# Bias products over 128 rows ahead of the group product in the first block of an eight-core hybrid kernel

## The chip, the cores and the metric

The kernel runs on the eight cores of one Trainium2 chip. Each core computes one of the eight images of the batch; the cores share nothing and don't talk to each other. The metric is the device time of the slowest core, in microseconds (us), as the median of several executions. TensorE (PE in the profile, PEld for its weight loads), VectorE (DVE), ScalarE (ACT) and GpSimd (POOL) each run their own program; SyncE (SP) issues the DMAs. They wait for each other through semaphores. TensorE's clock has two levels here, 2.4 and 1.2 GHz; the profile shows the level as granted clock, 1.00 and 0.50.

## The reference, cut to what matters

```python
x = _L0_conv_ref(x, ...)          # attention over 256 positions, gamma * out + x
x = x + _L1_conv_ref(_gn(x), ...) # group norm over groups of 4 channels, then 8-head attention
# inside _L1_conv_ref:
qkv = jnp.einsum('bchw,oc->bohw', x, W_qkv) + b_qkv[None, :, None, None]
# then: self-attention, mixture of 8 experts (2 kept), windowed attention, second mixture
```

One image is 128 channels by 256 positions, so one core works on one tile of 128 partitions and 256 columns, in float32. The change lies between the first block (`_L0_conv_ref`) and the query, key and value projection of the second (`_gn`, then `qkv`): the group norm needs mean and variance of each group of four channels, and the projection adds the bias `b_qkv` to each of its 384 outputs.

## The kernel before

Every engine's program is written out by hand in one `build` function, with one block per engine; each has the order of its own instructions, and nothing is scheduled by a planner. The 256 positions are two tiles of 128, counted by `t` (`NT` is 2, and `T(t)` are the columns of a tile). PSUM has eight banks.

The stretch that the change touches runs like this.

- SP issues the input DMAs in one queue: `wbc`, `wd`, `l1w`, the bias row `bqkv` (L258), `l2w`, `l3w`, the two large expert weights and the rest. ACT issues the image `xs`.
- POOL makes constants: `table_in`, `ones`, `ident` (L274), `groups4` (a 128 by 128 matrix that averages over groups of four), and zeroes pads (L288 and on).
- PE starts with ten products whose result nobody reads. The helper `drive(place, bank)` (L363) issues `DRIVE[place]` such products of bfloat16 zeros, 128 rows by 256 columns; here they are called idle products. They stand at some thirty places of the kernel.
- First block: PE multiplies the two small projections (L370), the scores (L394) and the values (L373); DVE takes negative maxima, scales the values by gamma into `d_s` (L947), inverts the row sums (L949) and copies the first turned tile of exponentials `ET0` (L952). In the loop over `t` the order is: values 0, reciprocal 0, copy of the turned tile, values 1, reciprocal 1. PE's output products (`outputs_l0`, L387) wait for both values (`s_ds`) and for the turned tiles.
- DVE adds the residual into `R_C` (L957, L958; `s_r0` counts the two tiles), takes the moments of each channel into `gmv` (L960 to L963, releasing `s_mm`), and then zeroes a part of the key tile `Kp` (L964).
- Meanwhile PE issues the bias product for the first tile's queries and keys (L413), the start of the group product with the small constant of the variance (L414), three idle products (`l0_stats`), waits for `s_mm`, multiplies `groups4` by `gmv` (L417, the group product), and goes on with the bias product for the second tile's queries and keys (L418), the two for the values (L420) and twelve idle products (`l0_norm`). The bias products are `ones[0:1, :]` times one row of `bqkv`: they contract over one row, and start the sums in PSUM to which the projections are added.
- DVE waits for the group product, takes mean and reciprocal root in a dozen tiny steps (L966 to L242), and writes the normalised image `XN_C0` (L971).
- PE projects it (L429 for queries and keys, L431 for values); ACT and DVE split the result for the heads, and the attention of the second block follows (L524, L450 and on).

The bank of the second bias product (L418) is bank 2, which the output products of the second tile use before it; the bank of the first (L413) is bank 1.

Of the kernel before, what the change touches and what calls it, by code (L numbers as in the profile page):

```python
# [16 lines left out]
F32 = mybir.dt.float32  # L17
# [8 lines left out]
P = 128  # L26
N = 256
NT = N // P
HEADS, HD = 8, 16
SLOT = 64  # L30
# [12 lines left out]
QK_BANKS, V_BANK, V3_BANK = {1: (1, 2), 3: (3, 4)}, 6, 7  # L43
# [5 lines left out]
RSQRT_P, RSQRT_Q, RSQRT_R, RSQRT_S = 3.07464311, 2.76640812, 0.65471816, 0.89713888  # L49

DRIVE = {
# [27 lines left out]
def build(nc, A, out):  # L79
    with ExitStack() as ctx:  # L80
        def sb(name, shape, dt=F32):
            return ctx.enter_context(nc.sbuf_tensor(name, shape, dt))

        def sem(name):
            return ctx.enter_context(nc.semaphore(name))

        bank = [ctx.enter_context(nc.psum_tensor(f"bank{k}", [P, 512], F32)) for k in range(8)]


        ident, ones, groups4 = sb("ident", [P, P]), sb("ones", [P, P]), sb("groups4", [P, P])  # L90
# [12 lines left out]
        wbc = sb("wbc", [P, P])  # L103
        wd = sb("wd", [P, P + 1])
        WdT, gamma = wd[:, 0:P], wd[:, P:P + 1]
        l1w, bqkv = sb("l1w", [P, 4 * P + 1]), sb("bqkv", [1, 3 * P])
        Wqkv1, Wp1, bp = l1w[:, 0:3 * P], l1w[:, 3 * P:4 * P], l1w[:, 4 * P:4 * P + 1]
        l2w = sb("l2w", [P, FT + 2 * EXPERTS])
        b1, Wg, b2T = l2w[:, 0:FT], l2w[:, FT:FT + EXPERTS], l2w[:, FT + EXPERTS:FT + 2 * EXPERTS]
# [9 lines left out]
        def of_experts(w):  # L119
# [23 lines left out]
        Qs, Kp = sb("Qs", [P, BLOCKS, N], F32R), sb("Kp", [P, HEADS, N], F32R)  # L143
# [42 lines left out]

        s_x, s_wb, s_wd, s_bqkv, s_l1w, s_l2w, s_W1, s_W2, s_l3w, s_exw, s_out = (sem("in_" + n) for n in (
            "x", "wbc", "wd", "qkv_bias", "l1", "l2", "W1", "W2", "l3", "experts", "stored"))
        s_drive, s_table = sem("drive_ready"), sem("table_loads")
        s_ident, s_groups, s_zero, s_kzero, s_consts, s_rope, s_picks = (sem(n) for n in (  # L190
            "ident", "groups4", "pads_zeroed", "key_pads_zeroed", "constants", "rope_weighted", "picks"))
        link_v, link_p = sem("vector_steps"), sem("pool_steps")
# [4 lines left out]
        s_r0, s_rb, s_mm, s_gm, s_xn0 = (sem("l0_" + n) for n in ("r", "r_biased", "moments", "group_moments", "xn"))  # L197
# [25 lines left out]
        T = lambda t: slice(t * P, (t + 1) * P)  # L223
# [28 lines left out]
        with nc.Block() as block:  # L252
            @block.sync
            def _(sp):
                sp.dma_start(wbc[:, :], A["wbc"]).then_inc(s_wb, 16)
                sp.dma_start(wd[:, :], A["wd"]).then_inc(s_wd, 16)
                sp.dma_start(l1w[:, :], A["l1w"]).then_inc(s_l1w, 16)
                sp.dma_start(bqkv[:, :], A["bqkv"]).then_inc(s_bqkv, 16)  # L258
                sp.dma_start(l2w[:, :], A["l2w"]).then_inc(s_l2w, 16)
                sp.dma_start(l3w[:, :], A["l3w"]).then_inc(s_l3w, 16)  # L260
                sp.dma_start(W1[:, :, :], A["W1"]).then_inc(s_W1, 16)
                sp.dma_start(W2[:, :, :], A["W2"]).then_inc(s_W2, 16)
                sp.dma_start(exw[:, :], A["exw"]).then_inc(s_exw, 16)
                sp.dma_start(Sdown[:, :], A["Sdown"]).then_inc(s_exw, 16)
                sp.wait_ge(s_ov, 1)
                sp.dma_start(out, out_s[:, :]).then_inc(s_out, 16)
                sp.wait_ge(s_out, 16)

            @block.gpsimd
            def _(pool):  # L270
                link = Chain(pool, link_p)
                nc.gpsimd.memset(table_in[:, :], 0.0).then_inc(s_table, 1)
                link(nc.gpsimd.memset(ones[:, :], 1.0))
                nc.gpsimd.affine_select(out=ident[:, :], in_=ones[:, :], compare_op=ALU.is_equal, fill=0.0,  # L274
                                        base=0, pattern=[[-1, P]], channel_multiplier=1).then_inc(s_ident, 1)
# [83 lines left out]
            def _(pe):  # L359
                def drive(place, b):  # L360

                    for _ in range(DRIVE[place]):
                        nc.tensor.matmul(bank[b][:, 0:N], drive_in[:, 0:P], drive_in[:, :], start=True, stop=True)  # L363
# [46 lines left out]

                pe.wait_ge(s_groups, 3)
                pe.wait_ge(s_bqkv, 16)
                nc.tensor.matmul(bank[QK_BANKS[1][0]][:, 0:2 * P], ones[0:1, :], bqkv[:, 0:2 * P], start=True, stop=False)  # L413
                nc.tensor.matmul(bank[0][:, 0:2], ones[0:1, :], eps_row[:, :], start=True, stop=False)  # L414
                drive("l0_stats", 5)
                pe.wait_ge(s_mm, 1)
                nc.tensor.matmul(bank[0][:, 0:2], groups4[:, :], gmv[:, :], start=False, stop=True).then_inc(s_gm, 1)  # L417
                nc.tensor.matmul(bank[QK_BANKS[1][1]][:, 0:2 * P], ones[0:1, :], bqkv[:, 0:2 * P], start=True, stop=False)  # L418
                for t in range(NT):
                    nc.tensor.matmul(bank[V_BANK][:, T(t)], ones[0:1, :], bqkv[:, 2 * P:3 * P], start=(t == 0), stop=False)  # L420
                drive("l0_norm", 5)

                def project(L, xn_c, W):
# [191 lines left out]
                for t in range(NT):  # L615
                    for kt in range(NT):
                        ins = nc.tensor.matmul(bank[6 + t][:, 0:P], E2[:, kt, T(t)], XN_T[0][:, kt, :],
                                               start=(kt == 0), stop=(kt == NT - 1))
# [29 lines left out]
                for i, (x, w) in enumerate(((XN_C[1], Wg_hi), (XN_C[1], Wg_lo), (XN_lo[1], Wg_hi))):  # L648
# [4 lines left out]
                    for t in range(NT):  # L653
                        ins = nc.tensor.matmul(bank[6][:, t * EXPERTS:(t + 1) * EXPERTS], x[:, T(t)], w[:, :],
                                               start=(t == 0 and i == 0), stop=(t == NT - 1 and i == 2), skip_group_check=True)
# [60 lines left out]
                for i, (x, w) in enumerate(((XN_C[3], router_hi), (XN_C[3], router_lo), (XN_lo[3], router_hi))):  # L716
# [3 lines left out]
                    for t in range(NT):  # L720
                        ins = nc.tensor.matmul(bank[4][:, t * EXPERTS:(t + 1) * EXPERTS], x[:, T(t)], w,
                                               start=(t == 0 and i == 0), stop=(t == NT - 1 and i == 2), skip_group_check=True)
# [3 lines left out]
                for e, (w, w_lo, done) in enumerate(((Sgate, Sgate_lo, s_G), (Sup, Sup_lo, s_Up))):  # L726
                    for i, (part, x) in enumerate(((w, XN_C[3]), (w_lo, XN_C[3]), (w, XN_lo[3]))):
                        ins = nc.tensor.matmul(bank[5][0:EH, e * N:(e + 1) * N], part, x[:, :], start=(e == 0 and i == 0),
                                               stop=(e == 1 and i == 2), skip_group_check=True)
# [20 lines left out]
                for n in range(2):  # L750
                    for e in range(2):
                        pe.wait_ge(s_c, 2 * n + e + 2)
                        ins = nc.tensor.matmul(bank[3][:, 0:N], Wdown[:, T(2 * n + e)], c_s[:, n, e * N:(e + 1) * N],  # L753
                                               start=False, stop=(n == 1 and e == 1), skip_group_check=True)
# [170 lines left out]
            def _(dve):  # L925
# [19 lines left out]
                for t in range(NT):  # L945
                    dve.wait_ge(s_d, t + 1)
                    nc.vector.tensor_scalar(d_s[:, t, :], bank[2 - t][:, T(t)], gamma, None, ALU.mult).then_inc(s_ds, 1)  # L947
                    dve.wait_ge(s_E0, t + 1)
                    nc.vector.reciprocal(rinv0[:, t:t + 1], rowsum0[:, t:t + 1]).then_inc(s_ri0, 1)  # L949
                    if t == 0:  # L950
                        dve.wait_ge(s_ET0, 1)
                        nc.vector.tensor_copy(ET0[:, :, T(0)], bank[5][:, 0:N].rearrange("p (k n) -> p k n", k=NT)).then_inc(s_ET0v, 1)  # L952
# [8 lines left out]
                link(ins)  # L961
                link(nc.vector.bn_aggr(gmv[:, :], gstats[:, :, :].rearrange("p t s -> p (t s)")))
                nc.vector.scalar_tensor_tensor(gmv[:, 1:2], gmv[:, 0:1], gmv[:, 0:1], gmv[:, 1:2], ALU.mult, ALU.add).then_inc(s_mm, 1)  # L963
                nc.vector.memset(Kp[0:SLOT, 1:HEADS:2, :].bitcast(F32), 0.0).then_inc(s_kzero, 1)  # L964
                dve.wait_ge(s_gm, 1)
                nc.vector.tensor_copy(gm[:, 0:1], bank[0][:, 0:1])  # L966
                link(nc.vector.tensor_scalar(gv[:, 0:1], bank[0][:, 0:1], bank[0][:, 0:1], 0.5, ALU.mult, ALU.mult))
# [1 line left out]
                for step in rsqrt_steps(1):  # L969
                    link(step())  # L970
                nc.vector.tensor_scalar(XN_C0[:, :], R_C[:, :], gm[:, 0:1], rstd[:, 0:1], ALU.subtract, ALU.mult).then_inc(s_xn0, 1)  # L971

                def rest_of_W1(chunks):

                    for c in chunks:
                        dve.wait_ge(s_w1h, c + 1)
                        nc.vector.tensor_tensor(W1_lo[:, FPC * c:FPC * (c + 1), :], W1[:, FPC * c:FPC * (c + 1), :],  # L977
                                                W1_hi[:, FPC * c:FPC * (c + 1), :], ALU.subtract).then_inc(s_w1l, 1)
# [267 lines left out]
```

## Time and profile before

| what | value |
|---|---|
| time, median of 3 runs (lowest, highest) | 114.39 us (114.09, 115.76) |
| the profiled execution's own time | 114.57 us |
| span of its slowest core (core 5) | 112.8 us |
| spans of the eight cores, 0 to 7 | 111.3, 111.6, 111.6, 110.3, 112.6, 112.8, 112.6, 111.6 us |
| mean granted clock of TensorE, cores 0 to 7 | 0.985, 0.999, 1.000, 1.000, 0.964, 0.964, 0.965, 0.985 |
| PE busy, core 5 | 101.0 us, 90% of the span |
| DVE, ACT, POOL busy, core 5 | 79.5, 60.0, 33.5 us |

A span runs from the first to the last instruction of a core. The execution's time is that of the slowest core and some time around its span. The cores run the same program on different images, so two cores of one execution can be laid side by side: what differs is when their inputs landed and which clock TensorE was granted.

### The profile page before, as it was taken

What the parts mean: (1) busy time and instruction counts of PE and PEld (TensorE: products, weight loads), DVE (VectorE), ACT (ScalarE), POOL (GpSimd) and SP (SyncE); (2) the same over time, 40 slices, a digit from 0 to 9 for tenths busy, and PEclk for the clock granted to TensorE, in tenths of its full rate; (3) what the DMA queues carried; (4) which work ended last, traced back from release to release, by engine and by line L of the source; (5) the groups of instructions that cost most, each with busy time, mean ns of one, the idle gap of its engine ahead of it and who ended that gap; (6) DMA issues with size and microseconds to landing.
All of it is one profiled execution on the core that took longest, in us unless ns stands there. A gap on an engine that the chain in (4) does not pass through costs nothing.

```text
span 112.8 us, 2058 instructions; the slowest of 8 cores (110.3 to 112.8 us)
## 1 busy us (share of the span) xinstructions
PE 101.0 (90%) x723; PEld 84.1 (75%) x723; DVE 79.5 (70%) x230; ACT 60.0 (53%) x134; POOL 33.5 (30%) x72
## 2 busy tenths in 40 slices
PE   6998999699898899799999999899669999889990
PEld 4566779588766667798999999698559897759850
DVE  5666814699668888799999995349886634465751
ACT  5150005947741643358999999447475563314600
POOL 7800067700000000009997877108000063000000
PEclk9999655999999999999999999999999999999997
DMA  2399998910000000000000000000000000000001
GB/s 81 107 304 302 296 302 325 336 64 0 0 0 6 0 0 0 0 0 3 6 3 0 0 0 0 0 6 3 0 0 0 0 6 0 0 0 0 6 0 47
DMA packets 1532, 6.21 MB, mean 55 GB/s; under 512 B 305, under 2 KB 882, under 8 KB 1266
## 3 DMA queue, kind: packets, MB, share of 16 engines
q1 hardware_dynamic: 1378, 5.95, 16.6%
q8 instruction: 6, 0.10, 0.3%
q10 hardware_dynamic: 144, 0.13, 0.3%
q14 instruction: 4, 0.03, 0.1%
HBM read 5.95 MB, written 0.13 MB: 54 GB/s over the span
## 4 chain that ended last, share of the span: by engine, by line
PE 66%; DVE 21%; ACT 6%; issue 4%; DVEq 0%; ACTq 0%
PE bank L644 12%; PE bank L637 6%; PE bank L363 5%; PE bank L477 4%; PE bank L639 3%; PE bank L524 3%; PE bank L504 3%; PE bank L711 3%; PE bank L429 2%; PE bank L469 2%; PE bank L753 2%; DVE negmax L999 2%; ACT ET L827 1%; DVE stats L1027 1%; DVE Kp L994 1%
## 5 line engine op out<-in xcount | busy, mean ns | idle before, releaser
L338 POOL TENSOR_TENSOR h_s<-ET 128x256 f32<-128x256 f32 x25 | 17.6, 731 | 31.1 <-ACT ET L888 30.5
L363 PE MATMUL bank<-drive_in 128*128 128x256 bf16 x163 | 24.5, 294 | 1.1 <-DVE drive_in L927 1.1
L363 PEld LDWEIGHTS bank<-drive_in 128*128 128x128 bf16 x163 | 16.9, 106 | 4.4 <-DVE drive_in L927 1.1
L1118 DVE TENSOR_TENSOR z_s<-bank,PB 128x1024 f32<-128x1024 f32 (+1 forms) x17 | 18.9, 1152 | 0.0
L888 ACT ACTIVATE ET<-z_s,l2w 128x512 f32<-128x512 f32 x26 | 16.7, 709 | 1.6 <-DVE z_s L1118 1.6
L644 PE MATMUL bank<-h_s,W 128*128 128x256 f32 x64 | 17.2, 380 | 0.1
L637 PE MATMUL bank<-XN_C,W_hi 128*128 128x256 f32 x32 | 12.6, 395 | 0.0
L644 PEld LDWEIGHTS bank<-h_s,W 128*128 128x128 f32 x64 | 10.7, 189 | 0.9 <-issue 0.3
L999 DVE TENSOR_REDUCE negmax<-bank 128x2 f32<-128x512 f32 (+1 forms) x16 | 8.5, 585 | 2.9 <-PE bank L446 1.9
L637 PE MATMUL bank<-XN_C,W_lo 128*128 128x256 f32 x32 | 9.0, 282 | 0.0
L639 PE MATMUL bank<-XN_lo,W_hi 128*128 128x256 f32 x32 | 8.9, 283 | 0.0
L827 ACT ACTIVATE ET<-bank 128x512 f32<-128x512 f32 (+1 forms) x16 | 7.3, 518 | 2.7 <-PE bank L477 2.5
L356 POOL TENSOR_TENSOR ex_lo<-exw,ex_hi 128x512 fp32r<-128x512 f32 (+1 forms) x3 | 2.9, 1011 | 12.7 <-DVE shift_T L1005 12.7
L637 PEld LDWEIGHTS bank<-XN_C,W_lo 128*128 128x128 f32 x32 | 6.1, 190 | 0.5
L637 PEld LDWEIGHTS bank<-XN_C,W_hi 128*128 128x128 f32 x32 | 6.1, 189 | 0.5
L477 PE MATMUL bank<-shift,pick_of 128*128 128x256 f32 (+2 forms) x32 | 5.7, 289 | 0.6 <-ACT shift L822 0.5
L469 PE MATMUL bank<-Qs,Kp 128*128 128x256 f32 (+2 forms) x32 | 6.1, 298 | 0.0
L639 PEld LDWEIGHTS bank<-XN_lo,W_hi 128*128 128x128 f32 x32 | 6.0, 189 | 0.0
L477 PEld LDWEIGHTS bank<-shift,pick_of 128*128 128x128 f32 x32 | 4.4, 190 | 1.4 <-ACT shift L822 1.4
L806 ACT CAST qk_T<-bank 128x256 fp32r<-128x256 f32 x4 | 1.3, 376 | 7.7 <-PE bank L429 7.7
L524 PE MATMUL bank<-ident,qk_T 128*128 128x128 f32 x32 | 4.2, 290 | 0.9 <-DVE qk_T L988 0.9
L977 DVE TENSOR_TENSOR W_lo<-W,W_hi 128x512 fp32r<-128x512 f32 x8 | 5.0, 678 | 0.0
(267 smaller groups left out, 209.9 us busy)
## 6 DMA issues: line engine op xcount, KB each, us to landing
W<-in_W SPq DMA_DIRECT2D x2, 2048.0 KB, 15.8
exw<-in_exw SPq DMA_DIRECT2D x1, 836.0 KB, 18.9
l3w<-in_l3w SPq DMA_DIRECT2D x1, 304.0 KB, 5.2
l1w<-in_l1w SPq DMA_DIRECT2D x1, 256.5 KB, 5.0
xs<-in_x ACTq DMA_DIRECT2D x1, 128.0 KB, 2.4
out<-XN_T SPq DMA_DIRECT2D x1, 128.0 KB, 2.0
wd<-in_wd SPq DMA_DIRECT2D x1, 64.5 KB, 2.9
wbc<-in_wbc SPq DMA_DIRECT2D x1, 64.0 KB, 2.1
```

The costliest lines, as they stand in the source:

```text
L338: nc.gpsimd.tensor_tensor(h_s[:, f % H_RING, :], g_s[:, f % G_RING, 0, :], g_s[:, f % G_RING, 1, :], ALU.add).then_inc(s_hp, 1)
L363: nc.tensor.matmul(bank[b][:, 0:N], drive_in[:, 0:P], drive_in[:, :], start=True, stop=True)
L469: nc.tensor.matmul(to[:, cols], Kp[:, u, T(kt)], Qs[:, u // HPB, queries], start=(not windowed and kt == 0), stop=False, skip_group_check= ...
L477: ins = nc.tensor.matmul(to[:, cols], picks[n][:, i, :], shift[g][:, queries], start=False, stop=(kt == NT - 1), skip_group_check=True)
L524: ins = nc.tensor.transpose(bank[3 + 2 * t + kind][:, T(b)], qk_T[:, t, kind, HPB * b:HPB * (b + 1), :, :].rearrange("p h r d -> p (h r d) ...
L637: nc.tensor.matmul(to, w[:, f, :], XN_C[1][:, :], start=(half == 0 and i == 0), stop=False, skip_group_check=True)
L639: nc.tensor.matmul(to, W1_hi[:, f, :], XN_lo[1][:, :], start=False, stop=(half == 1), skip_group_check=True).then_inc(s_U, 1)
L644: nc.tensor.matmul(bank[7][:, 0:N], W2[:, f, :], h_s[:, f % H_RING, :], start=(f == 0), stop=(f == FT - 1)).then_inc(s_D, 1)
L827: nc.scalar.activation(ET[:, u, 0:width], bank[S_RING + 1 + u % T_RING][:, 0:width], ACT.Exp, scale=HD ** -0.5).then_inc(s_E[L], 1)
L888: nc.scalar.activation(g, z, ACT.Gelu, bias=b1[:, f:f + 1]).then_inc(s_g, 1)
L999: nc.vector.tensor_reduce(negmax[:, :, u], bank[u % S_RING][:, 0:width].rearrange("p (t k) -> p t k", t=NT), AX.X, ALU.max, negate=True).t ...
L1118: nc.vector.tensor_tensor(z_s[:, pair % Z_RING, tiles, :, :], up[:, tiles, :, :].broadcast_to(shape), PB[:, None, :, :].broadcast_to(shape ...
```

## The change

- `bqkv` becomes a tile of 128 rows. POOL zeroes all of it (a new memset right behind that of `table_in`), and SP waits for that (`s_table` at 2) before it issues the DMA of the bias into row 0. SP's later DMAs (`l2w`, `l3w`, both expert weights and the rest) stand behind that wait.
- The bias products contract over all 128 rows (`ones[:, :]` and the whole of `bqkv`, 127 rows of it zero) instead of one.
- On PE the order becomes: start of the group product (with the small constant), bias product of the first queries and keys, both for the values, a wait for both tiles of `R_C` (`s_r0`), bias product of the second queries and keys, three idle products, the wait for the moments, the group product, and then 18 idle products instead of 12. No bias product is left behind the group product.
- On DVE both values `d_s` are made first, and then come reciprocal 0, copy of the turned tile, reciprocal 1.
- On DVE the memset of `Kp` moves from ahead of the group norm's steps to behind the normalised image.

```diff
-"l0_norm": 12,
+"l0_norm": 18,
-bqkv = sb("bqkv", [1, 3 * P])
+bqkv = sb("bqkv", [P, 3 * P])
 # SP
-sp.dma_start(bqkv[:, :], A["bqkv"]).then_inc(s_bqkv, 16)
+sp.wait_ge(s_table, 2)
+sp.dma_start(bqkv[0:1, :], A["bqkv"]).then_inc(s_bqkv, 16)
 # POOL
 nc.gpsimd.memset(table_in[:, :], 0.0).then_inc(s_table, 1)
+nc.gpsimd.memset(bqkv[:, :], 0.0).then_inc(s_table, 1)
 # PE
-nc.tensor.matmul(bank[QK_BANKS[1][0]][:, 0:2 * P], ones[0:1, :], bqkv[:, 0:2 * P], start=True, stop=False)
 nc.tensor.matmul(bank[0][:, 0:2], ones[0:1, :], eps_row[:, :], start=True, stop=False)
+nc.tensor.matmul(bank[QK_BANKS[1][0]][:, 0:2 * P], ones[:, :], bqkv[:, 0:2 * P], start=True, stop=False)
+for t in range(NT):
+    nc.tensor.matmul(bank[V_BANK][:, T(t)], ones[:, :], bqkv[:, 2 * P:3 * P], start=(t == 0), stop=False)
+pe.wait_ge(s_r0, NT)
+nc.tensor.matmul(bank[QK_BANKS[1][1]][:, 0:2 * P], ones[:, :], bqkv[:, 0:2 * P], start=True, stop=False)
 drive("l0_stats", 5)
 pe.wait_ge(s_mm, 1)
 nc.tensor.matmul(bank[0][:, 0:2], groups4[:, :], gmv[:, :], start=False, stop=True).then_inc(s_gm, 1)
-nc.tensor.matmul(bank[QK_BANKS[1][1]][:, 0:2 * P], ones[0:1, :], bqkv[:, 0:2 * P], start=True, stop=False)
-for t in range(NT):
-    nc.tensor.matmul(bank[V_BANK][:, T(t)], ones[0:1, :], bqkv[:, 2 * P:3 * P], start=(t == 0), stop=False)
 drive("l0_norm", 5)
 # DVE
 for t in range(NT):
     dve.wait_ge(s_d, t + 1)
     nc.vector.tensor_scalar(d_s[:, t, :], ...).then_inc(s_ds, 1)
+for t in range(NT):
     dve.wait_ge(s_E0, t + 1)
     nc.vector.reciprocal(rinv0[:, t:t + 1], ...).then_inc(s_ri0, 1)
...
 nc.vector.scalar_tensor_tensor(gmv[:, 1:2], ...).then_inc(s_mm, 1)
-nc.vector.memset(Kp[0:SLOT, 1:HEADS:2, :].bitcast(F32), 0.0).then_inc(s_kzero, 1)
 dve.wait_ge(s_gm, 1)
...
 nc.vector.tensor_scalar(XN_C0[:, :], ...).then_inc(s_xn0, 1)
+nc.vector.memset(Kp[0:SLOT, 1:HEADS:2, :].bitcast(F32), 0.0).then_inc(s_kzero, 1)
```

## Rows read from the trace of the kernel before

**Rows 1.** The spans and mean granted clocks of the cores.
```profile
core 3: 110.3 us, clock 1.000
...
core 5: 112.8 us, clock 0.964
```

**Rows 2.** Core 5, PE alone: stretch and length, busy (instructions), granted clock, DMA share, GB/s.
```profile
12.00:13.00 1.00, 1.00 (x6) 0.69 1.29 393
...
19.00:20.00 1.00, 1.00 (x10) 0.90 0.72 269
```

**Rows 3.** Timeline, core 5, PE: start, length, line, output and input, count, wait before.
```profile
11.51 0.38 PE L417 MATMUL bank<-gmv,groups 128*128 128x2 f32 x2 [0.70 <-DVE gmv L963]
...
13.32 2.74 PE L363 MATMUL bank<-drive_in 128*128 128x256 bf16 x12
15.86 1.91 PE L429 MATMUL bank<-l1w,XN_C 128*128 128x256 f32 x4
```

**Rows 4.** Timeline, core 3, PE (a float32 product is two instructions).
```profile
8.43 0.71 PE L387 MATMUL bank<-ET,d_s 128*128 128x128 f32 x4 [0.16 <-DVE d_s L947]
...
9.62 0.69 PE L413 MATMUL bank<-bqkv,ones 1*128 1x256 f32 x2
10.16 0.27 PE L414 MATMUL bank<-eps_row,ones 1*128 1x2 f32 x2
10.37 0.50 PE L363 MATMUL bank<-drive_in 128*128 128x256 bf16 x3
11.58 0.38 PE L417 MATMUL bank<-gmv,groups 128*128 128x2 f32 x2 [0.71 <-DVE gmv L963]
11.89 0.69 PE L418 MATMUL bank<-bqkv,ones 1*128 1x256 f32 x2
12.43 0.60 PE L420 MATMUL bank<-bqkv,ones 1*128 1x128 f32 x4
12.96 1.48 PE L363 MATMUL bank<-drive_in 128*128 128x256 bf16 x12
14.72 1.13 PE L429 MATMUL bank<-l1w,XN_C 128*128 128x256 f32 x4 [0.27 <-DVE XN_C L971]
```

**Rows 5.** Timeline, core 3, DVE.
```profile
6.85 0.34 DVE L947 TENSOR_SCALAR d_s<-bank,wd 128x128 f32<-128x128 f32 x1
...
7.69 0.42 DVE L952 COPY ET<-bank 128x256 f32<-128x256 f32 x1 [0.40 <-PE bank L378]
8.03 0.34 DVE L947 TENSOR_SCALAR d_s<-bank,wd 128x128 f32<-128x128 f32 x1
...
10.40 0.29 DVE L958 TENSOR_TENSOR R_C<-R_C,xs 128x128 f32<-128x128 f32 x1
...
11.30 0.22 DVE L963 SCALAR_TENSOR_TENSOR gmv<-gmv 128x1 f32<-128x1 f32 x1
11.68 0.91 DVE L964 MEMSET Kp<- 64x1024 f32 x1 [0.15 <-issue]
12.51 0.09 DVE L966 COPY gm<-bank 128x1 f32<-128x1 f32 x1
...
14.25 0.41 DVE L971 TENSOR_SCALAR XN_C<-R_C,gm,rstd 128x256 f32<-128x256 f32 x1
```

**Rows 6.** Timeline, core 2, PE.
```profile
9.53 0.57 PE L363 MATMUL bank<-drive_in 128*128 128x256 bf16 x2
9.93 0.65 PE L387 MATMUL bank<-ET,d_s 128*128 128x128 f32 x4
...
13.02 0.38 PE L417 MATMUL bank<-gmv,groups 128*128 128x2 f32 x2 [0.71 <-DVE gmv L963]
```

**Rows 7.** Timeline, core 5, DVE: its first read of the first block.
```profile
4.51 0.41 DVE L937 COPY bc_s<-bank 16x256 f32<-16x256 f32 x1 [0.82 <-PE bank L370]
```

**Rows 8.** Timeline, core 5, POOL.
```profile
3.51 0.52 POOL L288 MEMSET qk_T<- 128x512 f32 x1
```

**Rows 9.** Timeline, core 5, SP's queue.
```profile
2.15 0.42 SPq L258 DMA_DIRECT2D bqkv<-in_bqkv  x1
```

More of the change, by code:

```diff
@@ L105, in build @@
         WdT, gamma = wd[:, 0:P], wd[:, P:P + 1]
-        l1w, bqkv = sb("l1w", [P, 4 * P + 1]), sb("bqkv", [1, 3 * P])
+        l1w, bqkv = sb("l1w", [P, 4 * P + 1]), sb("bqkv", [P, 3 * P])
         Wqkv1, Wp1, bp = l1w[:, 0:3 * P], l1w[:, 3 * P:4 * P], l1w[:, 4 * P:4 * P + 1]
@@ L188, in build @@
             "x", "wbc", "wd", "qkv_bias", "l1", "l2", "W1", "W2", "l3", "experts", "stored"))
-        s_drive, s_table = sem("drive_ready"), sem("table_loads")
+        s_drive, s_table = sem("drive_ready"), sem("first_zeros")
         s_ident, s_groups, s_zero, s_kzero, s_consts, s_rope, s_picks = (sem(n) for n in (
```

2 rows, old and new, of the table DRIVE are left out of this document.

## The prediction

> **What bounds the kernel now.** I read the spans and clocks of all cores first, because the time is that of the slowest. Core 3 ends at 110.3 us with a mean granted clock of 1.000, core 5 at 112.8 us with 0.964 [rows 1], and core 2, in the table above, at 111.6 us with 1.000. So there are two ways to be late here, and the change must be weighed against both.
>
> The stretches of core 5 say where the first one lies: its granted clock is 0.69 between 12 and 13 us and 0.90 between 19 and 20 us [rows 2], with 0.50 in every stretch between. At a level of 0.50 below 1.00, that is a fall at about 12.4 us (0.31 of the stretch is missing, which is 0.62 us at half) and a rise at about 19.2 us. Ahead of the fall PE ran the bias product L413 over one row, the small constant, three idle products, waited 0.70 us for the moments, did the two-column group product, and was in bias products over one row again. By the means in the table, cores 4 and 6 fell like core 5, cores 7 and 0 for a shorter time, and 1, 2 and 3 hardly or not. On core 5 the twelve idle products behind that take from 13.32 to 15.86 us, 0.21 us each, and only then does the projection L429 start [rows 3]. On core 3 they are 0.11 us or so each (1.48 us for twelve with the last one's tail), and L429 at 14.72 us is held by DVE's normalised image [rows 4]. The two cores are level ahead of it (the group product at 11.51 and 11.58 us [rows 3, 4]), so the fall costs core 5 the 2.5 us between the spans.
>
> The second way is core 2. It doesn't fall, but two of its idle products at 9.53 us stand 0.40 us from the outputs behind them, 0.20 us each: the pace of the lower level, in which it did most of the first block [rows 6], though its mean shows 1.000: a level held from the start of the trace is not counted. Its outputs start at 9.93 us, 1.5 us behind core 3, and it ends 1.3 us behind it. The change touches nothing that PE does before that point, so this lateness stays.
>
> On a core with a full clock, the chain between the outputs and L429 is: outputs, DVE's residual and moments, group product, memset of `Kp`, the small steps, image, L429.
>
> **The change, part by part**, on core 3's rows (full clock), then on the others.
>
> *Values first on DVE.* Before, the outputs (8.43 us) wait for the second values, which DVE starts at 8.03 us because the copy at 7.69 us stands ahead [rows 4, 5]. With both values first, the second starts some 0.26 us behind the first, at about 7.1 us, where the engine was waiting; reciprocal 0 moves back by as much, and the copy still starts at 7.69 us, because PE's turn sets it. The outputs then wait for the copy: 7.69 + 0.42 = 8.11 us, plus the 0.06 us that stood between the values' end (8.37) and the product, about 8.2 us with PE's own queue. Gain 0.23 us. On core 2 PE's slow idle products end at the outputs' start [rows 6], so the gain there is 0 to 0.1 us; I take 0.
>
> *Bias products ahead of the group product.* Priced by the start-to-start distances of rows 4: second queries and keys 11.89 to 12.43, 0.54 us; both values 12.43 to 12.96, 0.53 us; constant 10.16 to 10.37, 0.21 us; three idle products 0.33 us. For 128 rows instead of one, no row shows this very product. The nearest ones bound it: 0.54 us by L413 and L418 over one row, and about 0.49 us by L429 over 128 rows with as many columns (1.13 us for two, less the tail of 0.16 us). I take 0.54. Outputs end their issue at 9.62 us on core 3, now 9.39. Then 0.21 + 0.54 + 0.53 gives 10.67 us. The wait for the second tile of `R_C` is over by 10.40 + 0.29 - 0.23 = 10.46 us plus a release [rows 5], so it costs nothing, with 0.2 us to spare; what would be queued behind it is the whole group product. Then 0.54 + 0.33: the group product can start at 11.54 us. The moments would allow 11.58 - 0.23 = 11.35 us. So PE, which waited 0.71 us here, becomes the late one by 0.2 us, and the group product moves from 11.58 only to 11.54 us. Bounds: 11.35 (if 128 rows are quicker) to 11.65 us. On core 2 the same sum from its outputs (9.93 + 1.19 as on core 3, so 11.1 us) gives 11.1 + 0.21 + 0.54 + 0.53 + 0.54 + 0.33 = 13.2 us against 13.02: later by 0.2 us.
>
> *The memset of `Kp` behind the image.* Before, DVE starts it while PE does the group product and reads that product only when the memset lets it, at 12.51 us, though PE was done at 11.58 + 0.38 = 11.96 us [rows 4, 5]. With about 0.05 us for the release, DVE could read at 12.01: gain 0.50 us. Behind the image (14.25 + 0.41 us, less the gain) DVE has nothing to do until ACT has taken up the results of L429, which run to 14.72 + 1.13 us less the gain; the memset is 0.91 us, so it costs nothing there. If that cover were gone, up to 0.91 us. PE wants its zeros only at the scores, far behind.
>
> *Idle products, 12 to 18.* They follow the group product after 0.31 us (11.58 to 11.89), at 11.85 us on core 3, and 18 of 0.11 us issue until 13.85 us. The image is ready at 14.66 - 0.54 = 14.12 us, so at a full clock they hide behind DVE with some 0.3 us left. At 0.21 us each they would run to 15.6 us.
>
> *POOL and SP.* The new memset is 384 columns wide; 512 columns take 0.52 us [rows 8], so 0.4 us. It delays `ident` and all of POOL's constants by that, and DVE's `picks` and first `Kp` memset behind `ident`; DVE then waited 0.82 us for L370 [rows 7], which covers it. It ends at about 1.3 us, ahead of SP's turn at the bias, 2.15 us [rows 9], so SP's wait, and all the transfers behind it, lose nothing. If POOL took twice as long, still nothing.
>
> *The clock.* This is the largest term, and no row of before shows PE in the new order. What speaks for a full clock: PE runs 128-row products from the outputs on, is no longer short of work ahead of the group product, and goes on with 128-row idle products; cores 1 to 3 kept 1.00 with less. I take it that no core falls.
>
> Before trusting that, one rule: the Trainium skill, "TensorE: Matmul & The Clock Gate", section "HAM oscillation", has the clock fall when PE idles between bursts for long, and the section on loading the stationary operand says that the number of rows doesn't matter for its time. By that, one-row products keep PE busy like any others, and replacing them would not alter the clock. The trace disagrees with the first: core 5 fell with no wait above 0.70 us. Whether the rows or the waits were the reason, no run here shows yet; the result of that rule is rival A.
>
> *The sum.* Core 3: 0.04 + 0.50 = 0.54 us, 109.8 us. Core 5 without the fall runs like core 3: about 109.7 us. Core 2: 0.50 - 0.2 = 0.3 us, 111.3 us; core 1, late like it but with a full clock at its outputs, 111.05 us. The slowest core is now one with a late first rise: 111.05 to 111.3 us. The profiled execution took 114.57 - 112.8 = 1.77 us around its span: 112.8 to 113.1 us. That execution was 0.18 us above the median, so against the median 112.65 to 112.9; I say **112.8 us**, 1.4% below 114.39. A measurement of this kernel can tell about 2% from no change.
>
> **The rivals.** *A, the clock falls as before.* On core 5 the idle products start at 11.78 us, five or six run before 12.4 us and some 12 at 0.21 us after it: L429 at 15.0 us instead of 15.86. The stretch at 0.50 ends when it did, so work that came 0.86 us forward is done slowly, and about half of that is given back: gain 0.4 to 0.8, 114.0 us. For it: the fall was there on five cores. Against it: the one-row products and the wait that preceded it are gone.
>
> *B, slower.* The price stands ahead of the group product: 0.21 + 0.54 + 0.53 + 0.54 + 0.33 = 2.15 us of products that a late core must now issue before it. If the clock is still at the lower level there, they take 4.3 us. Core 2 came up just before its outputs; a core that comes up only behind them starts the group product at 15.4 instead of 13.2 us, and from about 1.5 us of that delay on it ends later than core 5 did before. All 2.15 us and the 18 idle products behind it partly slow, 115 to 117 us. Against it: core 2, one of the two latest here, had the full clock by its bias products (its group product shows the 0.38 us of core 3's, [rows 4, 6]).
>
> *C, no core is late in the first rise.* Then the slowest is one of those between: from core 3's 109.8 us to halfway to core 2, 110.5 us, so 111.6 to 112.3 us, middle 112.0. How many cores are late is the execution's own matter; cores 1 and 2 were here.
>
> *D, PE as the new bound costs more* (a slower bias product, the wait for `R_C`): each 0.1 us there is 0.1 us at the end, inside the range.
>
> **How the numbers follow.** Forecast 0.60 (112.4 to 113.3 with D), C 0.20 (111.6 to 112.3), A 0.15, B 0.05. The range leaves out B and the lower part of C: 111.8 to 114.0 us. Faster by over 2% is below 112.1 us: most of C and a little of the forecast, 0.20. Slower by over 2%, above 116.7 us: part of B, 0.03. The rest, 0.77, is within 2%.
>
> **What would show it.** Right: granted clock 1.00 from 10 to 20 us on all cores; L429 waiting for the image on every core; DVE's read of the group product about 0.05 us behind its end; the group product without a wait for `s_mm`; the slowest cores those whose outputs L387 start last. Wrong: a stretch at 0.50 anywhere between 10 and 20 us, idle products at 0.21 us ahead of L429, or a wait at SP's bias DMA. The prediction fails most easily in the first rise, which the change doesn't touch and which sets the slowest core.

## The result and the profile after

The changed kernel takes 113.1 us in the median of four executions (112.06 to 113.66), where 112.8 was predicted. Its ratio to the kernel before is 0.9884, with a 95% interval of 0.9838 to 0.993; the four executions of before that stand against it took 114.09 to 116.0 us. Slow executions, in which one die ran longer at a lower clock or the time lay over 1.5% above the fastest of the kernel, are left out of this and every ratio and count of cores below (four of the ten with VectorE's edits alone). A second measurement of the same kernel gave 0.9893 (0.983 to 0.9956), median 113.11 us. So it is faster by 1.1%, less than the 2% that was called the limit of one measurement, but clear of 1 twice.

Line numbers of PE shift by two to six in the changed kernel: the idle products are L365, the outputs L389, the group product L423, the projection L432.

The spans of the profiled execution come first, as in [rows 1].

```profile
core 1: 111.0 us, clock 1.000
core 2: 109.5 us, clock 1.000
core 3: 109.6 us, clock 1.000
core 4: 110.0 us, clock 0.997
core 5: 111.9 us, clock 1.000
```

Core 5 had a mean of 0.964 before. Its stretches, PE alone, answer to [rows 2]: start and end, length, busy (instructions), granted clock, DMA share, GB/s.

```profile
12.00:13.00 1.00, 1.00 (x7) 1.00 0.98 377
13.00:14.00 1.00, 1.00 (x11) 1.00 1.14 360
...
19.00:20.00 1.00, 1.00 (x11) 1.00 1.02 367
```

No fall is left, on this core or any other: in all four executions no core has a mean below 0.995. In the profiled one the few thousandths of cores 0 and 4 are lost in the last microsecond of the span, between 109 and 110 us (granted clock 0.73 and 0.66), where PE has nothing to do. Core 3 is the clean pair to [rows 4], PE:

```profile
8.14 0.68 PE L389 MATMUL bank<-ET,d_s 128*128 128x128 f32 x4
...
9.31 0.38 PE L415 MATMUL bank<-eps_row,ones 1*128 1x2 f32 x2
9.62 0.70 PE L416 MATMUL bank<-bqkv,ones 128*128 128x256 f32 x2
10.15 0.61 PE L418 MATMUL bank<-bqkv,ones 128*128 128x128 f32 x4
10.60 0.60 PE L420 MATMUL bank<-bqkv,ones 128*128 128x256 f32 x2
11.03 0.49 PE L365 MATMUL bank<-drive_in 128*128 128x256 bf16 x3
11.36 0.29 PE L423 MATMUL bank<-gmv,groups 128*128 128x2 f32 x2
11.51 2.12 PE L365 MATMUL bank<-drive_in 128*128 128x256 bf16 x18
13.96 1.13 PE L432 MATMUL bank<-l1w,XN_C 128*128 128x256 f32 x4 [0.33 <-DVE XN_C L974]
```

and to [rows 5], DVE:

```profile
6.73 0.60 DVE L950 TENSOR_SCALAR d_s<-bank,wd 128x128 f32<-128x128 f32 x2
7.24 0.15 DVE L953 RECIPROCAL rinv<-rowsum 128x1 f32<-128x1 f32 x1
7.57 0.42 DVE L956 COPY ET<-bank 128x256 f32<-128x256 f32 x1 [0.17 <-PE bank L380]
...
10.99 0.22 DVE L967 SCALAR_TENSOR_TENSOR gmv<-gmv 128x1 f32<-128x1 f32 x1
11.68 0.16 DVE L969 COPY gm<-bank 128x1 f32<-128x1 f32 x1 [0.48 <-PE bank L423]
...
13.49 0.41 DVE L974 TENSOR_SCALAR XN_C<-R_C,gm,rstd 128x256 f32<-128x256 f32 x1
14.06 0.91 DVE L975 MEMSET Kp<- 64x1024 f32 x1 [0.15 <-issue]
```

The reader sees three things. The moments end at 10.99 + 0.22 = 11.21 us and VectorE reads the group product at 11.68: 0.47 us later, where it was 12.51 - 11.52 = 0.99 us before, with the memset between. PE has no wait from the outputs to the end of the 18 idle products. And the projection waits 0.33 us for the image, so those products are still hidden. From outputs to projection it is 13.96 - 8.14 = 5.82 us, against 14.72 - 8.43 = 6.29 before.

What holds the slowest core is told by its first products. Core 5, PE:

```profile
1.11 2.31 PE L365 MATMUL bank<-drive_in 128*128 128x256 bf16 x10 [1.11 <-DVE drive_in L930]
4.25 1.19 PE L372 MATMUL bank<-xs,wbc 128*128 128x256 f32 x2 [0.83 <-DMA xs<-in_x]
5.24 0.63 PE L365 MATMUL bank<-drive_in 128*128 128x256 bf16 x2
```

Its image landed late, PE stood idle for 0.83 us, and the first block then ran slowly (its outputs start at 10.40 us, core 3's at 8.14). The wait for the image alone does not decide it: core 1 of the same execution waited 0.18 us and was late too (outputs at 9.76), core 2 waited 0.36 us and was not (8.28). Eight of the 32 cores of the four executions end after 110.8 us with a full mean, and one of them is the slowest in three executions; the fourth has none and takes 112.06 us.

### The profile page after: what moved, and what is told of

Its sections match the earlier page's. It is cut to its first block, busy times and chain, and to the rows that moved or that the text cites. A ratio compares the mean times of both kernels' runs of the same rounds, so it can differ in the third digit from the quotient of the medians.

```text
span 111.9 us, 2071 instructions; the slowest of 8 cores (109.5 to 111.9 us)
## 1 busy us (share of the span) xinstructions
PE 99.8 (89%) x729; PEld 83.7 (75%) x729; DVE 79.9 (71%) x230; ACT 59.9 (54%) x134; POOL 33.9 (30%) x73
## 4 chain that ended last, share of the span: by engine, by line
PE 64%; DVE 21%; ACT 7%; issue 4%; DMA 3%; ACTq 0%; DVEq 0%
PE bank L647 13%; PE bank L640 6%; PE bank L480 4%; DMA xs<-in_x 3%; PE bank L642 3%; PE bank L507 3%; PE bank L527 3%; PE bank L714 3%; PE bank L472 2%; PE bank L396 2%; PE bank L756 2%; DVE negmax L1003 2%; PE bank L365 1%; ACT ET L830 1%; DVE stats L1031 1%
## 5 line engine op out<-in xcount | busy, mean ns | idle before, releaser
L365 PE MATMUL bank<-drive_in 128*128 128x256 bf16 x169 | 24.1, 285 | 1.1 <-DVE drive_in L930 1.1
L365 PEld LDWEIGHTS bank<-drive_in 128*128 128x128 bf16 x169 | 17.3, 104 | 3.9 <-DVE drive_in L930 1.1
L472 PEld LDWEIGHTS bank<-Qs,Kp 128*128 128x128 f32 x32 | 4.9, 192 | 0.1
```

Of the source, the lines that this page charges most:

```text
L472: nc.tensor.matmul(to[:, cols], Kp[:, u, T(kt)], Qs[:, u // HPB, queries], start=(not windowed and kt == 0), stop=False, skip_group_check= ...
```

## The experiments

Every comparison below is with executions of the kernel before on the same chip. "Fell" counts cores whose mean granted clock is below 0.99; "late" counts cores that did not fall and end after 110.8 us.

**One row again.** Bias products over one row, all else as changed.

```diff
-nc.tensor.matmul(bank[...][:, 0:2 * P], ones[:, :], bqkv[:, 0:2 * P], ...)
+nc.tensor.matmul(bank[...][:, 0:2 * P], ones[0:1, :], bqkv[0:1, 0:2 * P], ...)
```

> The changed kernel with its bias products over one row again, all else as changed. Theory R (the one-row products let the clock fall): some cores show 0.50 again between 10 and 20 us, with mean granted clocks of 0.96 to 0.985 on several of the eight in each execution; idle products at 0.21 us run past the image on them, and the slowest core ends 1.5 to 2.5 us later than in the changed kernel, about 114 to 115 us. Theory O (the order did it: no wait ahead of the group product, no bias products behind it): all cores stay at 0.995 or more and the time is that of the changed kernel, ratio to the kernel before about 0.988.

Measured: 0.988 (0.9842 to 0.9918); 0 of 80 cores fell, while 121 of 216 cores of the kernel before, run beside it, did. Theory O holds for this run: with the new order, one-row products let no core fall. Its core 2, PE, has no wait ahead of the group product and no bias product behind it:

```profile
9.60 0.67 PE L416 MATMUL bank<-bqkv,ones 1*128 1x256 f32 x2
...
11.10 0.50 PE L365 MATMUL bank<-drive_in 128*128 128x256 bf16 x3
11.44 0.28 PE L423 MATMUL bank<-gmv,groups 128*128 128x2 f32 x2
11.58 2.13 PE L365 MATMUL bank<-drive_in 128*128 128x256 bf16 x18
```

The time is that of the changed kernel as well (0.9884 and 0.9893), so in the new order the 128 rows show no gain of their own.

**128 rows alone.** The kernel before, with only this and the zeroing that it needs (POOL's memset, SP's wait).

```diff
-nc.tensor.matmul(bank[...][:, 0:2 * P], ones[0:1, :], bqkv[:, 0:2 * P], ...)
+nc.tensor.matmul(bank[...][:, 0:2 * P], ones[:, :], bqkv[:, 0:2 * P], ...)
```

> The kernel before with its bias products over 128 rows, in the old order, with twelve idle products and the old order of VectorE. Theory R: no core falls between 10 and 20 us (all means 0.995 or more), the projection starts about 0.3 us behind the image's start-to-end on every core, and the slowest core gains only what the fall cost: ratio about 0.99. Theory O: the cores fall as before (means of 0.964 to 0.985 on four or five of them), ratio 1.00. Both: VectorE reads the group product 0.93 us behind its start, as before, since the memset stands there.

Measured: 0.994 (0.9908 to 0.9973); 0 of 80 cores fell. So theory R holds for this run as well, with the wait and the products behind the group product still in place. Its core 3, PE:

```profile
11.44 0.38 PE L419 MATMUL bank<-gmv,groups 128*128 128x2 f32 x2 [0.70 <-DVE gmv L965]
11.68 0.68 PE L420 MATMUL bank<-bqkv,ones 128*128 128x256 f32 x2
12.20 0.61 PE L422 MATMUL bank<-bqkv,ones 128*128 128x128 f32 x4
12.64 1.47 PE L365 MATMUL bank<-drive_in 128*128 128x256 bf16 x12
14.58 1.13 PE L431 MATMUL bank<-l1w,XN_C 128*128 128x256 f32 x4 [0.47 <-DVE XN_C L973]
```

The same wait of 0.70 us as before, and no fall behind it. The two theories were put as rivals, and the runs make them two sufficient causes: the fall needed the one-row products and the old order together, and the change takes away both.

Two things limit this. Every run without a fall also has POOL's zeroing and SP's wait, and every run with one lacks them, and no run separates them. That the zeroing is not the cause is argued, not shown: it ends at 0.81 + 0.42 = 1.23 us (core 5 of the changed kernel), and in the run with 128 rows alone PE has the same products in the same order as before, with the same wait. And the run with one row again had the 18 idle products and VectorE's edits beside the new order; one-row products in the new order with twelve idle products were not run. VectorE's edits alone do not prevent the fall, as shown below.

Which cores fall goes with the first rise, the moment at which the clock record in a core's trace first grants the full clock. Three profiled executions have one-row products in the old order: that of before, that with VectorE's edits alone and that of before with twelve idle products at the start. In them all 17 cores with a first rise between 4.95 and 7.36 us fell, and none of the seven others, which rose by 4.92 us or at 8.97 us and later. In the profiled executions of the two runs above, seven cores rose between 5.31 and 7.22 us, and none fell. So cores 3 and 5 of the kernel before can have level rows and yet differ: they rose at 4.67 and at 5.54 us.

**Twelve idle products instead of 18.**

```diff
-"l0_norm": 18,
+"l0_norm": 12,
```

> The changed kernel with twelve idle products behind the group product instead of 18. If the six added ones only fill the wait for the image: no core's clock falls, the projection starts at the same distance from the image, and the time is that of the changed kernel within 0.3 us. If they hold the clock up: cores whose PE then stands idle for about 1 us ahead of the projection show 0.50 in 10 to 25 us, means of 0.96 to 0.985, and the slowest ends 1 to 2.5 us later.

Measured: 0.9918 (0.9891 to 0.9945), median 113.09 us, 0 of 80 cores fell. On core 2 PE now waits 0.98 us for the image, not 0.33 as in the changed kernel; from outputs to projection it is 15.89 - 10.08 = 5.81 us, as there:

```profile
13.44 1.47 PE L365 MATMUL bank<-drive_in 128*128 128x256 bf16 x12
15.89 1.13 PE L432 MATMUL bank<-l1w,XN_C 128*128 128x256 f32 x4 [0.98 <-DVE XN_C L974]
```

The six added products only fill a wait, and the time is that of the changed kernel within the 0.3 us expected.

**VectorE's two edits alone**, on the kernel before.

```diff
+for t in range(NT):
     dve.wait_ge(s_E0, t + 1)
...
-nc.vector.memset(Kp[0:SLOT, 1:HEADS:2, :].bitcast(F32), 0.0).then_inc(s_kzero, 1)
 dve.wait_ge(s_gm, 1)
...
+nc.vector.memset(Kp[0:SLOT, 1:HEADS:2, :].bitcast(F32), 0.0).then_inc(s_kzero, 1)
```

> The kernel before with VectorE's two changes only (both values first, memset of the keys behind the image). Theory: on cores whose clock stays up, VectorE reads the group product about 0.45 us behind its start instead of 0.93, the outputs start about 0.2 us earlier, and the projection 0.6 to 0.7 us earlier; on cores that fall the idle products hold the projection and nothing is gained but the 0.2 us. The fall stays (means of 0.96 to 0.985 on several cores), so the slowest core and the time stay: ratio 0.995 to 1.00. Rival: if the steps of VectorE alone made the gain, the ratio is 0.99.

Measured: 0.997 (0.9937 to 1.0004); 26 of 48 cores fell. Two of its cores, PE and the image on DVE, show where the gain goes: core 4 kept its clock, core 1 fell.

```profile
14.57 1.48 PE L363 MATMUL bank<-drive_in 128*128 128x256 bf16 x12
15.42 0.41 DVE L971 TENSOR_SCALAR XN_C<-R_C,gm,rstd 128x256 f32<-128x256 f32 x1
15.89 1.12 PE L429 MATMUL bank<-l1w,XN_C 128*128 128x256 f32 x4
```

```profile
13.04 2.74 PE L363 MATMUL bank<-drive_in 128*128 128x256 bf16 x12
13.51 0.41 DVE L971 TENSOR_SCALAR XN_C<-R_C,gm,rstd 128x256 f32<-128x256 f32 x1
15.58 1.91 PE L429 MATMUL bank<-l1w,XN_C 128*128 128x256 f32 x4
```

On core 4 the projection starts 0.06 us behind the end of the image (15.83 us), as in the changed kernel, and the idle products end just then. From outputs (10.12 us) to projection it is 5.77 us, where core 2 of the kernel before, late like it, has 6.23. So at the full clock the gain of the memset is there in the old order too. On core 1 the image ends at 13.92 us, and the idle products, at 0.21 us each, hold the projection until 15.58: there the gain is lost, and a fallen core is the slowest in all six executions counted. The rows alone give 0.6%, VectorE's edits alone 0.3%, the whole 1.1%; the intervals are too wide to say whether the parts add up.

**The memset back**, in the changed kernel.

```diff
+nc.vector.memset(Kp[0:SLOT, 1:HEADS:2, :].bitcast(F32), 0.0).then_inc(s_kzero, 1)
 dve.wait_ge(s_gm, 1)
...
-nc.vector.memset(Kp[0:SLOT, 1:HEADS:2, :].bitcast(F32), 0.0).then_inc(s_kzero, 1)
```

> The changed kernel with the memset of the keys ahead of the group norm's steps again, as before. VectorE then reads the group product about 0.9 us behind its start instead of 0.32, so the projection starts 0.5 to 0.6 us later on every core; the idle products, which end 0.3 us ahead of the image in the changed kernel, hide it nowhere. Ratio 0.993 to 0.994, no core below a mean of 0.99. Rival: if something else is late there, the time stays at 0.989.

Measured: 0.994 (0.9907 to 0.9974), 0 of 72 cores fell. Core 1, DVE and PE:

```profile
11.97 0.09 DVE L970 COPY gm<-bank 128x1 f32<-128x1 f32 x1
14.17 1.13 PE L432 MATMUL bank<-l1w,XN_C 128*128 128x256 f32 x4 [0.77 <-DVE XN_C L975]
```

VectorE reads the group product at 11.97 us, 0.84 behind its start at 11.13, and the projection waits 0.77 us for the image instead of 0.33: it is 0.44 us later, a little less than the 0.5 to 0.6 expected. With the memset back the gain is 0.6%, not 1.1%: by these ratios a little under half of the change's gain is this memset, though the intervals overlap.

**Filling the start.** Three ways, beside the changed kernel once more.

```diff
-"l0_start": 10, "l0_bc": 2,
+"l0_start": 10, "l0_bc": 4,     # four while the projections are copied
+"l0_start": 12, "l0_bc": 2,     # twelve at the start
+"l0_start": 12, "l0_bc": 4,     # both
```

> The changed kernel once more, on the chip and between the runs of the next three, to compare them with: ratio about 0.988, no core below a mean of 0.99, between a quarter and a third of the cores late in the first rise (spans over 110.8 us), and in nearly every execution one of these is the slowest.

> The changed kernel with four idle products instead of two while ScalarE and VectorE copy the two small projections (between 4.9 and 5.4 us PE waits 0.17 us at the lower level, more at the full one). Theory: PE's gaps in the first six us keep the clock at the lower level on the late cores; filled, fewer cores are late (under 15% over 110.8 us), the others lose up to 0.25 us at the lower level (two products of 0.21 us, less the wait of 0.17), and the slowest core ends near 110.5 us: ratio about 0.98. Rival: the first rise hangs on when the image lands and on the execution; the share stays at a quarter to a third and the time at 0.988 or up to 0.2 us worse.

> The changed kernel with twelve idle products at the very start instead of ten: they run to about 3.7 us instead of 3.25, where PE waits for the image on cores where it lands late. Theory: the gap of 0.1 to 0.9 us ahead of the first projection is what keeps the late cores at the lower level; filled, the share of late cores falls to under 15%, the others start the first projection 0.1 to 0.3 us later, ratio 0.98 to 0.985. Rival: the share stays and the time is up to 0.3 us worse, ratio 0.99.

> Both fillings together. Theory: PE has no gap over 0.1 us before 5.5 us on most cores, so hardly any core is late (under 10%), slowest core near 110.5 us, ratio 0.978 to 0.983. Rival: the share of late cores stays, and the time is 0.3 to 0.5 us above that of the changed kernel, ratio 0.99 to 0.995.

| kernel | ratio (95% interval) | late cores | last core of any execution |
|---|---|---|---|
| changed, again | 0.9893 (0.983 to 0.9956) | 10 of 32 | 111.6 us |
| four at the copies | 0.9795 (0.9743 to 0.9846) | 0 of 32 | 110.5 us |
| twelve at the start | 0.9784 (0.9734 to 0.9834) | 0 of 32 | 110.3 us |
| both | 0.9792 (0.9742 to 0.9843) | 0 of 32 | 110.4 us |

Either filling alone removes every late core, and the second adds nothing. So the theory put for twelve at the start, that the gap ahead of the first projection keeps the late cores at the lower level, was too narrow: four at the copies leave that gap as it is (0.20 and 0.26 us on cores 4 and 6), and no core is late. Whether it is the filled gap or simply the added work that counts is not separated by these runs. The first products of a core with twelve (its middle rise; PE, core 3 of the second measurement of that kernel):

```profile
1.11 2.74 PE L365 MATMUL bank<-drive_in 128*128 128x256 bf16 x12 [1.11 <-DVE drive_in L930]
3.64 1.06 PE L372 MATMUL bank<-xs,wbc 128*128 128x256 f32 x2
```

There is no wait ahead of the first projection. That a landing as late as core 5's above would be covered too was not met in these runs.

**Twelve at the start, in the kernel before.**

```diff
-"l0_start": 10,
+"l0_start": 12,
```

> The kernel before with twelve idle products at the very start instead of ten. If there are two separate ways of being late, the late first rise goes (few or no cores over 111 us with a mean of 0.99 or more) and the fall between 10 and 20 us stays (several cores at 0.96 to 0.985, spans up to 112.5 us), so the time hardly moves: ratio 0.995 to 1.00. Rival: if a late first rise and the fall are one thing, the cores stop falling too, and the ratio is 0.985 or less.

Measured: 1.0015 (0.9997 to 1.0033); 36 of 72 cores fell, and late cores went from 30 of the 67 unfallen to 4 of 36 (counted from 111 us for the kernel before, whose clean cores end at 110.3). The two ways of being late can be cured one without the other, and the fall sets the slowest core, so curing the late rise gains nothing until the fall is gone. They are not unrelated, since both go with the first rise: in the profiled execution of before the two late cores rose at 8.97 and 9.90 us, the five that fell between 5.54 and 7.36.

**A leaner start of the group product**: twelve idle products at the start, one instead of three ahead of the group product, and reciprocal 0 ahead of the second values.

```diff
-"l0_start": 10, ... "l0_stats": 3,
+"l0_start": 12, ... "l0_stats": 1,
 # VectorE: values 0, reciprocal 0, values 1, copy of the turned tile, reciprocal 1
```

> The changed kernel with twelve idle products at the start, reciprocal 0 of VectorE ahead of the second values again (the copy of the turned tile still behind them), and one idle product instead of three ahead of the group product. The group product should start when the moments are there, 0.1 to 0.15 us earlier than with three; the reciprocal no longer holds PE (a wait of 0.22 us on cores with a middling first rise). Against twelve idle products alone: 0.1 to 0.3 us less, ratio about 0.976. Rival: with fewer products ahead of the group product the clock falls again on some cores, ratio 0.985 or more.

> The changed kernel with twelve idle products at the start once more, to compare the previous one with: ratio 0.978 to 0.980, no core below 0.99, none over 110.8 us.

Measured: 0.9803 (0.9781 to 0.9825) against 0.9801 (0.9778 to 0.9823) for twelve at the start alone. No gain, and the two traces say why. First the leaner kernel, core 2, PE and DVE:

```profile
10.93 0.38 PE L423 MATMUL bank<-gmv,groups 128*128 128x2 f32 x2
```

```profile
10.66 0.22 DVE L966 SCALAR_TENSOR_TENSOR gmv<-gmv 128x1 f32<-128x1 f32 x1
11.35 0.16 DVE L968 COPY gm<-bank 128x1 f32<-128x1 f32 x1 [0.47 <-PE bank L423]
```

Then the weight load of the group product, in the leaner kernel's core 2 and in the changed kernel's core 3:

```profile
10.93 0.30 PEld L423 LDWEIGHTS bank<-gmv,groups 128*128 128x128 f32 x2 [0.34 <-DVE gmv L966]
```

```profile
11.26 0.30 PEld L423 LDWEIGHTS bank<-gmv,groups 128*128 128x128 f32 x2
```

In the leaner kernel the group product starts 0.05 us behind the moments (10.88), together with its weight load, and is read 0.42 us after its start. In the changed kernel it starts 0.15 us behind them (11.21 to 11.36) and is read after 0.32 us, but its weight load started 0.05 us behind them there too, while the idle products still ran. In both VectorE reads 0.47 us behind the moments: queued behind other products, the group product takes less time of its own, 0.29 us against 0.38.

## Why the prediction was right or wrong, step by step

*No core falls.* Right, on all 32 cores of the four executions and on 32 more in the second measurement. The text left open whether the rows or the waits had been the reason: by the runs either part of the change is enough, within the limits said above. One of its supports was none: cores 1 to 3 "kept 1.00 with less", but their first rises, at 8.97, 9.90 and 4.67 us, lay outside the range in which cores fell. The rule of the Trainium skill weighed ahead ("TensorE: Matmul & The Clock Gate", "HAM oscillation": the clock falls on long idle gaps between bursts) misses these rows: the fall came with no wait above 0.70 us since PE's first product, and the same wait with 128-row products brought none. What the same page of the Trainium skill says under "LDWEIGHTS (loading the stationary operand)", that the number of rows doesn't matter for the time of a weight load, agrees: the two loads of such a bias product took 0.29 us over one row (core 3 before) and 0.30 over 128 (core 3 changed). The products as a whole are level too: from the constant to the group product it is 2.09 us in the run with one row (core 2) and 2.05 over 128 rows (core 3), though single steps differ (the last bias product 0.54 and 0.43 us). In the old order the chip tells them apart all the same, in the clock.

*Who is slowest then.* Right in kind: a core with a late first rise in three executions of four, at 111.05 to 111.3 us by the prediction and 111.2 to 111.9 by measurement. The size was too low: in the profiled execution the slowest core's outputs start at 10.40 us, where core 2, on which the sum was worked out, has 9.93. That the median still came within 0.3 us of the forecast is in part luck, since one execution of the four had no late core. Rival C, no late core, 112.0 us, is the fourth execution (112.06) and all runs with the start filled. That the number of late cores is the execution's own matter was too weak: it hangs on what PE does in the first six us, and the late rise can be removed.

*The group product late by 0.2 us.* Missed. The product does start behind the moments, by 0.15 us, but its weight load starts 0.05 us behind them and VectorE reads the result 0.47 us behind them, both as in the leaner kernel. So PE did not become the late one, and the 0.19 us that this term took off the gain should have been nothing. Three prices were off beside it: the last bias product 0.43 us (10.60 to 11.03), not 0.54, the two for the values 0.45 (10.15 to 10.60), not 0.53, and the constant 0.31 (9.31 to 9.62), not 0.21. The same term made the gain of a late core 0.3 us; from outputs to projection the late cores took 6.23 and 6.30 us before (cores 2 and 1) and 5.82 after (cores 1 and 5), a gain of 0.41 to 0.48.

*The memset.* 0.50 us predicted; the time from moments to read shrank by 0.99 - 0.47 = 0.52, of which 0.07 is lost again, since VectorE's first small copy now takes 0.16 us rather than 0.09 and the image starts 1.81 us after the read, not 1.74.

*Values first.* 0.23 us predicted. Core 3's outputs came 0.29 us earlier, but its scores' maxima did so by 0.11 us already (5.96 against 6.07), so 0.18. The cover named for the moved reciprocal fails on cores with a middling rise; core 0 of the changed kernel, PE:

```profile
8.35 0.32 PE L385 MATMUL bank<-ident,rinv 128*128 128x128 f32 x1 [0.22 <-DVE rinv L953]
```

*The sum for a clean core.* 0.54 us predicted, 0.18 + 0.47 = 0.65 at the projection and about 0.6 at the end (110.3 - 0.11 - 109.6). The errors are of opposite sign: the group product's 0.19 us too little, the values 0.05 and the memset about 0.05 too much.

*POOL and SP.* As predicted: the memset takes 0.42 us, and SP issues the bias at 2.15 us as before, [rows 9].

*Idle products.* As predicted, hidden with 0.3 us left. At a full clock they neither cost nor give anything.

## What to carry to other kernels

On several cores, find out first in how many separate ways a core can be the slowest: curing one of them only brings the next, as the kernel before with a filled start shows from the other side (1.0015, where the same edit gives 1% behind the change). Where TensorE's clock falls in a stretch that looks busy, look at when each core's clock first rose, at how many rows the products use and in which order they stand around a wait, and test each alone. A step that the trace shows as late by a little may cost nothing: compare when its result is read, not when it starts.

## What the runs showed of the hardware that was not expected

Products over one row, around a wait of 0.70 us, were followed by a fall of the granted clock on 121 of 216 cores (beside the later runs 13 of 48 and 69 of 136); over 128 rows, of which 127 were zero, on 0 of 80. In the profiled executions the cores that fell were those whose clock had first risen between 4.95 and 7.36 us. A two-column product took 0.29 us with its weight load under running products, and 0.38 behind a wait. And two more idle products at the start, 0.4 us of work that nobody reads, took every late core away (0 of 32, where the changed kernel had 10 of 32) and with it 1% of the whole time.
